# Softmax division by row sums moved from VectorE to GpSimd, with GpSimd's two low-part subtractions in exchanged order

### What is the reference?

```python
# x: (128, 120, 512), adj: (120, 120)
h = relu(layernorm(x))
# eigenvectors U of the normalised Laplacian of adj, once for all batches
agg = einsum('vn,bvd->bnd', U, h)
out = relu(agg @ W1 + b1) @ W2 + b2
# attention over the 512 columns of each batch, on 256 pooled ones
g_x     = maxpool2(conv(out, g_w, g_b)).transpose(0, 2, 1)
theta_x = conv(out, th_w, th_b).transpose(0, 2, 1)
phi_x   = maxpool2(conv(out, ph_w, ph_b))
f = einsum('blc,bcm->blm', theta_x, phi_x)          # 512 x 256 per batch
y = einsum('blm,bmc->blc', softmax(f, -1), g_x).transpose(0, 2, 1)
z = batchnorm(conv(y, wo_w, wo_b)) + out
x = x + einsum('nv,bvd->bnd', U, z) + z
h = relu(layernorm(x))
x = x + einsum('bnf,nm->bmf', h, adj * adj) + bias
```

### Which lines change?

VectorE keeps the reciprocal and no longer divides. GpSimd waits for the reciprocal, makes the four multiplications of batch c and signals `p_scaled`; this stands in its program behind the mean of batch e and in front of both low parts. `x2L` now comes before `hpL`. No operation is dropped, and sizes and number types stay as they are.

```diff
 # vector_step
                     dve.wait_ge(exp_done, c.count(4))
                     dve.reciprocal(rinv[:, s, :], rsum[:, s, :]).then_inc(inv_ready, 1)
-                    dve.wait_ge(inv_ready, c.count())
-                    for k in range(KC):
-                        last = dve.tensor_scalar(p2[:, s, k, :], p2[:, s, k, :], rinv[:, s, k:k + 1], None, ALU.mult)
-                    last.then_inc(p_scaled, 1)
 # factors_step (GpSimd)
-                e, f = a.plus(-4), a.plus(-5)
+                c, e, f = a.plus(-2), a.plus(-4), a.plus(-5)
                 if e.exists():
                     ...
                     pool.tensor_tensor(out=ln2[:, s, 3:4], ...).then_inc(mean2_ready, 1)
+                if c.exists():
+                    pool.wait_ge(inv_ready, c.count())
+                    for k in range(KC):
+                        last = pool.tensor_scalar(p2[:, c.n % 2, k, :], p2[:, c.n % 2, k, :], rinv[:, c.n % 2, k:k + 1], None, ALU.mult)
+                    last.then_inc(p_scaled, 1)
+                if a.exists():
+                    pool.wait_ge(x2H_ready, a.count())
+                    pool.tensor_tensor(out=x2L[0:N, a.n % 4, :], in0=x2[:, a.n % 2, :], in1=x2H[0:N, a.n % 4, :],
+                                       op=ALU.subtract).then_inc(x2L_ready, 1)
                 if f.exists():
                     pool.wait_ge(hpH_ready, f.count())
                     pool.tensor_tensor(out=hpL[:, f.n % 2, :], in0=hp[:, f.n % 2, :], in1=hpH[:, f.n % 2, :],
                                        op=ALU.subtract).then_inc(hpL_ready, 1)
-                if a.exists():
-                    pool.wait_ge(x2H_ready, a.count())
-                    pool.tensor_tensor(out=x2L[0:N, a.n % 4, :], in0=x2[:, a.n % 2, :], in1=x2H[0:N, a.n % 4, :],
-                                       op=ALU.subtract).then_inc(x2L_ready, 1)
                 if e.exists():
                     ...
```

### What did one profiled run look like?

The page is one execution under the profiler, slowest core; times in us unless marked ns, Lnnn a source line. Parts: engine busy times, 40 slices in busy tenths (PEclk is TensorE's granted clock), DMA queues, the critical chain, the costliest instruction groups (busy, mean ns, idle before and its releaser), DMA issues.

```text
span 675.3 us, 11583 instructions; the slowest of 8 cores (672.1 to 675.3 us)
## 1 busy us (share of the span) xinstructions
PE 420.6 (62%) x2454; PEld 342.0 (51%) x2454; DVE 574.7 (85%) x4039; ACT 278.1 (41%) x942; POOL 216.9 (32%) x715
## 2 busy tenths in 40 slices
PE   1777767666665544443327677363025899999993
PEld 1666555555444433322117666252013688888872
DVE  2888888888888899999999898999983788999982
ACT  1333333333333333333338665022000568777773
POOL 6333333333333333333333521001000124444443
PEclk9999999999999999999999657555555999999997
DMA  5900000000000000000000000000000000111112
GB/s 102 199 2 0 1 1 1 0 2 1 1 0 2 1 2 2 0 1 3 0 1 0 1 2 0 0 1 1 0 0 1 0 2 16 30 30 30 31 36 68
DMA packets 7109, 9.75 MB, mean 14 GB/s; under 512 B 2317, under 2 KB 2949, under 8 KB 7039
## 3 DMA queue, kind: packets, MB, share of 16 engines
q1 hardware_dynamic: 7039, 9.01, 5.9%
HBM read 5.07 MB, written 3.93 MB: 13 GB/s over the span
## 4 chain that ended last, share of the span: by engine, by line
DVE 59%; PE 28%; issue 6%; POOL 4%; ACT 3%; POOLq 0%; DVEq 0%; ACTq 0%
PE bank L1212 14%; DVE reflect_cols L383 8%; DVE inv_pivots L575 7%; DVE Qt L579 5%; PE bank L1217 4%; PE bank L1218 3%; PE bank L1219 3%; DVE u_norm L383 2%; DVE mcol L383 2%; DVE reflect_cols L442 2%; DVE pair_scratch L383 2%; DVE piv L660 2%; DVE inv_piv L656 2%; DVE reflect_cols L476 2%; DVE cweight L383 2%
## 5 line engine op out<-in xcount | busy, mean ns | idle before, releaser
L1212 PE MATMUL bank<-rowpick,refl 119*118 119x119 f32 (+58 forms) x236 | 50.7, 311 | 81.9 <-DVE refl L496 53.3
L969 POOL TENSOR_TENSOR A<-urow_outer,A 118x118 f32<-118x118 f32 (+58 forms) x118 | 36.8, 312 | 179.3 <-ACT urow_outer L1045 179.3
L1055 ACT ACTIVATE refl<-refl 118x1 f32<-118x1 f32 (+58 forms) x118 | 23.9, 203 | 147.5 <-DVE refl L383 147.5
L1212 PEld LDWEIGHTS bank<-rowpick,refl 119*118 119x118 f32 (+58 forms) x236 | 32.5, 189 | 88.9 <-POOL rowpick L977 88.2
L1212 PE MATMUL bank<-refl,reflect_cols 119*119 119x3 f32 (+58 forms) x236 | 43.0, 251 | 34.5 <-DVE reflect_cols L383 34.1
L1212 PE MATMUL bank<-ident,mcol 118*118 118x118 f32 (+58 forms) x236 | 53.5, 322 | 13.9 <-DVE mcol L383 11.1
L575 DVE RECIPROCAL inv_pivots<-Qt 120x14 f32<-120x14 f32 x354 | 60.6, 213 | 0.3
L1212 PEld LDWEIGHTS bank<-refl,reflect_cols 119*119 119x119 f32 (+58 forms) x236 | 32.6, 193 | 55.8 <-DVE reflect_cols L383 55.3
L579 DVE TENSOR_TENSOR Qt<-Dl,inv_pivots 120x14 f32<-120x14 f32 x354 | 48.9, 174 | 0.0
L1045 ACT ACTIVATE urow_outer<-bank,mcol 118x118 f32<-118x118 f32 (+58 forms) x118 | 35.0, 297 | 30.2 <-DVE mcol L383 30.2
L1212 PEld LDWEIGHTS bank<-ident,mcol 118*118 118x118 f32 (+58 forms) x236 | 32.2, 190 | 23.3 <-DVE mcol L383 20.0
(11 more groups left out here) (426 smaller groups left out, 1493.2 us busy)
## 6 DMA issues: line engine op xcount, KB each, us to landing
x_all<-in_x_dram SPq DMA_DIRECT2D x4, 960.0 KB, 17.2
out_dram<-o SPq DMA_DIRECT2D x16, 240.0 KB, 2.4
w_s<-in_L_gnn_W_dram SPq DMA_DIRECT2D x2, 256.0 KB
b_s<-in_L_gnn_b_dram SPq DMA_DIRECT2D x1, 240.0 KB
wo_s<-in_L_gnn_wo_w_dram SPq DMA_DIRECT2D x1, 60.0 KB
gwb<-in_L_gnn_g_w_dram SPq DMA_DIRECT2D x1, 60.0 KB
phb<-in_L_gnn_ph_w_dram SPq DMA_DIRECT2D x1, 60.0 KB
thb<-in_L_gnn_th_w_dram SPq DMA_DIRECT2D x1, 60.0 KB
```

The lines of the kernel that those rows point to most:

```text
L969: pool.tensor_tensor(out=A1[0:n, 0:n], in0=urow_outer[0:n, 0:n], in1=A[0:n, 0:n], op=ALU.add).then_inc(A1_ready, 1)
L1055: act.activation(refl[0:n - 1, FREE_A, n - 1:n], refl[0:n - 1, COLUMN_A, n - 1:n], ACT.Copy).then_inc(am_ready, 1)
L1212: return te.matmul(dst, lhsT, rhs, start=True, stop=True)
```

### How fast was the old version?

| what | value |
|---|---|
| time, median of 3 | 677.01 us |
| the profiled execution: time, span | 677.02 us, 675.3 us |
| spans of the 8 cores | 672.1 to 675.3 us |
| VectorE busy over the span | 574.7 us (85%) |
| TensorE matmul busy | 420.6 us (62%) |
| ScalarE busy | 278.1 us (41%) |
| GpSimd busy | 216.9 us (32%) |
| 588 to 600 us, within the batches | TensorE 12.00, VectorE 11.24, ScalarE 9.97, GpSimd 4.97 us busy of 12.00; granted clock 1.00 |
| first step with a softmax (from about 530 us) | TensorE idle 0.65 us before the first product at 536.28 us, ended by `x2L`; the bias addition of VectorE began at 533.43 us, the matmul ahead of it ended at 532.87 us |

### What was predicted before the run?

TensorE, busy 12.00 of 12.00 us, was taken to set the period, so steps keep their length. The sum was 677.0 - 0.4 (first softmax) + 1.0 (last softmax) = 677.6 us, between 675.8 and 680.5.

### What happened to the run time?

The edit cost 2.4% of the run time.

The change makes the kernel slower: 693.01 us, median of 4 runs (692.57 to 693.61), against 676.86 us in the runs of before taken with it. The ratio is 1.0244, with a 95% interval of 1.0226 to 1.0262, which is 16.2 us.

A forecast was written before the change was run, and what follows sets the result against it.

The forecast's parts named there:

- That nothing would be gained in the full pipeline: Full steps: 1.14 us of division leaving VectorE buys almost nothing, since the bias addition waits for TensorE's matmul anyway.
- The price of the multiplication: GpSimd's division: one-input multiplication estimated at 0.55 us, 2.2 us for four, against 0.73 us interpolated for a two-input operation.
- How much fits: Full step: division from 589.75 to 592.0 us, before transposes at 593.12; x2L ends 0.4 us ahead of the matmul.
- The strongest rival that the forecast named: GpSimd's multiplication costs 0.85 us, TensorE loses about 0.6 us in some 13 steps: 687 us; slower by over 0.3%: 0.25.
- GpSimd's load: Full steps: rises from about 4.1 to 6.3 us of an 8.4 us period, so the steps keep their length.
- The start and the end of the pipeline: First softmax step: about 0.4 us won, bias addition no longer behind the division; last softmax: hpL starts 1.0 us later, lost.

### Why was the prediction wrong?

The forecast was 677.6 us, 0.6 us more than before, with steps of unchanged length. The kernel took 693.0 us.

**The main cause.** The division on GpSimd takes 3.64 us per batch and became a link of a chain that closes once per step: reciprocal, division, `x2L`, the products of the next step, VectorE's work on them, the next reciprocal. This chain is 9.20 us long, where TensorE alone had set steps of 8.30 us on average (8.37 us from the sixth batch on). Two runs show that both halves of this sentence are needed. With the reciprocal made earlier, and the whole division still 3.63 us on GpSimd, the kernel took 679.7 us instead of 693.0. With the multiplication in a shorter form, 2.33 us for four, in the unchanged order, it took 677.8 us.

**That nothing would be gained in the full pipeline: right.** The forecast said that TensorE sets the period and that 1.14 us less on VectorE buy nothing. In the run with the early reciprocal VectorE was busy 9.00 of 12 us instead of 11.24, and the steps stayed at 8.30 us.

**The price of the multiplication: wrong, and this is the step that failed.** It was taken as 0.55 us, below a two-input operation of the same width (0.73 us, interpolated), since it has one input fewer. It took 0.93 us, so the division took 3.64 us where the forecast had 2.2. The direction of the argument was wrong too: the multiplication as a two-input operation, with the reciprocal broadcast along the row, takes 0.61 us for the same 128x256 block, less than the one-input form. Why the one-input form is the slower one stays open. (Whether a subtraction of 256 columns takes the interpolated 0.73 us no run shows.) In the changed kernel all 64 lie between 922 and 938 ns, also those of the last softmax, where VectorE has nothing to do from 669.86 us (669.17 + 0.69) until the division ends at 672.40:

```profile
L1016 POOL TENSOR_SCALAR p<-p,rinv x64: 922/927/938, 532.5 to 671.5; 128x256 f32<-128x256 f32 x64
```

So 0.93 us is the price of this form on this engine and no effect of VectorE's work beside it in this kernel. The Trainium skill, on the page "GPSIMD Engine Reference", section 4.1, says that one-input elementwise work on GpSimd is roughly at line rate and two-input work about two times slower than VectorE's. For this form the trace disagrees, and the measurement decides: 927 ns, against 350 ns on VectorE for the same block and 613 ns for GpSimd's own two-input form. That page's advice to leave elementwise multiplications to VectorE is borne out by the same 350 ns against 927.

**How much fits: right in its threshold.** The forecast's numbers gave the division until about 592.6 us before TensorE would wait (the start of `x2L` at 592.23 and 0.4 us to spare), from a start at 589.75: 2.85 us. The measured 3.64 us lie 0.8 us above that, and the full steps became 0.82 us longer (9.19 against 8.37). With the multiplications in the two-input form the four took 2.33 us, and with half of the blocks left on VectorE GpSimd's two took 2.0 us; both lie below, and the steps kept their length. So the runs place the threshold between 2.33 and 3.64 us, and the size of the loss agrees with 2.85. The strongest rival that the forecast named, four slow multiplications of 0.85 us and 687 us, was this mechanism; it got too small a chance, and its price was a little low. Its sum was rough too: `x2L` 0.9 us late with 0.4 us to spare makes 0.5 us per step and not 0.6, and it left out the loss at the first softmax.

**What was not seen: the wait ahead of the division.** The forecast let the division start where VectorE's had, behind `qL` in VectorE's program. On VectorE that place cost nothing. On GpSimd it left the engine idle for 1.59 us in each step, although the last exponential's row sum had been there for 1.6 us. GpSimd's load was put at 6.3 us of a step and said to fit; even at the true price it fits, since the run with the early reciprocal does all of it in steps of 8.30 us. A load that fits in the period says nothing of a chain that doesn't.

**The start and the end of the pipeline: right in kind, one wrong in sign, one too small.** At the first softmax 0.4 us were to be won, and 1.2 us were lost, again by the length of the division (from the second start of the product of `phT` to the third, the step that holds the first division, it took 7.33 us before and 8.54 after): VectorE did add the bias earlier, at 532.93 us, but `x2L` had to wait until 536.11. With half of the blocks on GpSimd the same step took 7.04 us, so 0.3 us were won. All eight cores agree on these three lengths to within 0.02 us, while the step before the first division differs between the cores of one kernel by up to 0.7 us (8.26 to 8.94 us before) and is left out here for that. At the end 1.0 us was forecast and 3.5 measured. The last `hpL` behind a division started 672.37 - 668.49 = 3.88 us after the last reciprocal, against 656.03 - 654.62 = 1.41 before, which is 2.5 us; the other 1.0 us came one step earlier, where the division still held the transposes, for the last reciprocal came 11.47 us behind the sixteenth start and 10.46 before. In the run with the early reciprocal the end lost 2.4 us.

### What carries over to other kernels?

Before an operation is moved to an engine with idle time, write down the chain through it, from the value it waits for to the first wait of the limiting engine, and compare the chain with the period; the engine's load is not the test. An operation that moves should take its input's producer along: here moving the reciprocal forward by three operations gave back 13.3 of the 16.2 us. And the price of an operation is taken from its own form on its own engine, since fewer inputs did not mean less time.

### What was not expected of the hardware?

- On GpSimd a multiplication of 128x256 by a scalar per partition takes 928 ns, and the same multiplication as a two-input operation with the scalar broadcast along the row takes 613 ns.
- VectorE and GpSimd slow each other when VectorE multiplies by a scalar per partition. With half of the division on each, one block took a median of 461 ns on VectorE (350 ns in the kernel before, where GpSimd did not divide) and 1000 ns on GpSimd (927 in the changed kernel, where VectorE did not divide). The first line is the kernel before, the other two are the one with halves:

```profile
L848 DVE TENSOR_SCALAR p<-p,rinv x64: 345/350/356, 532.4 to 655.6; 128x256 f32<-128x256 f32 x64
```

```profile
L849 DVE TENSOR_SCALAR p<-p,rinv x32: 353/461/572, 532.0 to 654.4; 128x256 f32<-128x256 f32 x32
L1021 POOL TENSOR_SCALAR p<-p,rinv x32: 916/1000/1088, 532.1 to 655.3; 128x256 f32<-128x256 f32 x32
```

The kernel before had a mild case of it, `hpL` beside VectorE's division, and the move took it away. The twelve `hpL` that began before VectorE's division had ended took 1.42 to 1.46 us, the four behind the last division 1.26 to 1.28. The first line is the kernel before, from the view of the tile:

```profile
L1019 POOL TENSOR_TENSOR hpL<-hp,hpH x16: 1262/1424/1462, 557.3 to 668.8; 121x512 fp32r<-121x512 f32 x16
```

and the second the changed one:

```profile
L1024 POOL TENSOR_TENSOR hpL<-hp,hpH x16: 1263/1285/1310, 564.9 to 685.1; 121x512 fp32r<-121x512 f32 x16
```

The Trainium skill, "GPSIMD Engine Reference", section 8, names such contention with VectorE instructions in a mode that uses both ports or with two inputs from SBUF. The trace shows a slowdown with VectorE's multiplications, by the numbers above; which mode they ran in no trace shows. With two inputs from SBUF it shows little: in the run with the reciprocal made earlier, VectorE's `h1TL`, 128x120 from two such inputs, ran beside GpSimd's division in 14 of 16 batches and took a median of 275 ns, as in the changed kernel (274), where GpSimd was idle at that point; only the first division was lengthened there, to 3.77 us. None of this changed the main result, since in the full steps nothing waited for the 0.14 us of `hpL`.
